# Splitting the transposes that add x to the middle over two row tiles

## The edit

The transposes of x at the middle (L323 of before) are cut as those of the output are: a tile of 112 pixels becomes pixels 0 to 63 and 64 to 111, each a transpose of a row tile of its own, and the two that follow one another belong to two different chunks. Four passes go over the chunks (0, 1), (2, 3), (1, 0) and (3, 2). The third and the fourth pass wait until the first and the second have ended, by a new semaphore; ScalarE is told of the first pair of chunks after the third pass and of the second pair after the fourth. The transposes for conv1 are as before.

```diff
 CROSSED = ((0, 1), (2, 3), (1, 0), (3, 2))
 HALF = P // 2
+
+SHARES = (slice(0, HALF), slice(HALF, TILE))
...
+        mid_half = sem("mid_half")
         mid_filled = sem("mid_filled")
...
-                for c in range(CHUNKS):
+                for k, cs in enumerate(CROSSED):
+                    if k >= 2:
+
+                        pe.wait_ge(mid_half, 4 * w + 2 * part + k - 1)
                     for t in range(n):
-                        tr = pe.matmul(ps[:, c, TILE * t:TILE * (t + 1)],
-                                       x_sb[:, uw, first + t, P * c:P * (c + 1)], ident_sb[0:TILE, 0:TILE],
-                                       start=False, stop=True, is_transpose=True, skip_group_check=True)
-                    if c % 2 == 1:
-                        tr.then_inc(mid_filled, 1)
+                        for rows, c in zip(SHARES, cs):
+                            tr = pe.matmul(ps[:, c, TILE * t + rows.start:TILE * t + rows.stop],
+                                           x_sb[rows, uw, first + t, P * c:P * (c + 1)], ident_sb[rows, rows],
+                                           start=False, stop=True, is_transpose=True, skip_group_check=True)
+                    tr.then_inc(mid_half if k < 2 else mid_filled, 1)
```

## The computation

```python
# one block, called twice (L0, L1); bn is a per-channel scale and shift
h = group_conv1x1(x, w1, b1)                       # 512 -> 128 channels, 8 groups
h = jax.nn.relu(bn(h, bn1_g, bn1_b, bn1_m, bn1_v))
h = channel_shuffle(h, G)
h = bn(depthwise3x3(h, dw_w, dw_b), bn2_g, bn2_b, bn2_m, bn2_v)
h = bn(h, bn3_g, bn3_b, bn3_m, bn3_v)
h = bn(group_conv1x1(h, w2, b2), bn4_g, bn4_b, bn4_m, bn4_v)   # 128 -> 512
return jax.nn.relu(x + h)
```

## Baseline

| what | value |
|---|---|
| median of 3 runs | 2087.86 us (2086.93 to 2088.15) |
| profiled execution: its time, its span | 2088.89 us, 2087.1 us |
| TensorE (PE) busy | 1990.0 us, 95% |
| TensorE weight loads (PEld) busy | 1450.1 us, 69% |
| VectorE (DVE) busy | 1974.7 us, 95% |
| ScalarE (ACT) busy | 1703.2 us, 82% |
| mean granted TensorE clock | 0.982 of full speed |
| chain that ended last, by engine | PE 77%, issue 8%, ACT 7%, DVE 4%, DMA 3% |

### Its profile

The page is one execution under the profiler, slowest core; times in us unless marked ns, Lnnn a source line. Parts: engine busy times, 40 slices in busy tenths (PEclk is TensorE's granted clock), DMA queues, the critical chain, the costliest instruction groups (busy, mean ns, idle before and its releaser), DMA issues.

```text
span 2087.1 us, 73606 instructions
## 1 busy us (share of the span) xinstructions
PE 1990.0 (95%) x29730; PEld 1450.1 (69%) x29730; DVE 1974.7 (95%) x2135; ACT 1703.2 (82%) x2307; POOL 554.5 (27%) x1033
## 2 busy tenths in 40 slices
PE   3899999999999999999999999999999999999986
PEld 2567777777677777777777777777777777777765
DVE  4999999999999999999999999999999999999983
ACT  1778888888888888888888888888888888888864
POOL 1222222222222232232222222222222322222221
PEclk7999999999999999999999999999999999999997
DMA  5589999999999999999999999999999999999945
GB/s 129 134 241 261 259 260 263 264 256 259 261 259 260 259 262 262 260 257 262 259 262 258 262 259 262 259 263 256 260 261 260 261 262 260 261 262 257 258 158 161
DMA packets 243579, 518.19 MB, mean 248 GB/s; under 512 B 25984, under 2 KB 26240, under 8 KB 243328
## 3 DMA queue, kind: packets, MB, share of 16 engines
q1 hardware_dynamic: 210560, 411.39, 68.7%
q0 software_dynamic: 32768, 102.83, 18.6%
HBM read 205.84 MB, written 205.52 MB: 197 GB/s over the span
## 4 chain that ended last, share of the span: by engine, by line
PE 77%; issue 8%; ACT 7%; DVE 4%; DMA 3%; POOL 0%; ACTq 0%; SPq 0%; DVEq 0%
PE ps L323 17%; PE ps L301 16%; PE ps L355 11%; PE ps L315 11%; PE ps L345 9%; ACT out_sb L453 7%; PE ps L291 7%; PE ps L338 5%; DVE acc_sb L615 3%; DMA q_sb<-acc_sb 2%; PE ps L319 2%; POOL q_sb L242 0%; DMA x_sb<-x 0%; ACT h_sb L422 0%; PE ps L278 0%
## 5 line engine op out<-in xcount | busy, mean ns | idle before, releaser
L615 DVE SCALAR_TENSOR_TENSOR acc_sb<-h_sb,taps_sb,acc_sb 128x784 f32<-128x784 f32 x2048 | 1950.0, 1031 | 66.8 <-ACT h_sb L422 60.7
L242 POOL DMA_DIRECT2D q_sb<-acc_sb x1024 | 547.5, 537 | 1511.7 <-DVE acc_sb L615 1486.6
L453 ACT ACTIVATE out_sb<-ps 112x1024 f32<-112x1024 f32 (+1 forms) x512 | 441.4, 914 | 210.4 <-PE ps L355 210.4
L442 ACT ACTIVATE mid_sb<-ps 128x896 f32<-128x896 f32 (+1 forms) x512 | 394.7, 822 | 99.0 <-PE ps L323 99.0
L323 PEld LDWEIGHTS ps<-ident_sb,x_sb 112*128 112x128 f32 x3584 | 351.6, 143 | 105.5 <-issue 105.5
L291 PE MATMUL ps<-ident_sb,x_sb 112*128 112x112 f32 x3584 | 395.7, 262 | 11.3 <-DMA x_sb<-x 9.1
L323 PE MATMUL ps<-ident_sb,x_sb 112*128 112x112 f32 x3584 | 405.7, 265 | 0.0
L412 ACT COPY xt_sb<-ps 128x896 f32<-128x896 f32 (+1 forms) x512 | 392.7, 829 | 11.3 <-PE ps L291 10.9
L291 PEld LDWEIGHTS ps<-ident_sb,x_sb 112*128 112x128 f32 x3584 | 353.6, 142 | 23.5 <-issue 13.6
L422 ACT ACTIVATE h_sb<-ps,shift_c 128x448 f32<-128x448 f32 (+1 forms) x512 | 274.0, 591 | 35.7 <-PE ps L301 34.3
L315 PE MATMUL ps<-q_sb,w_sb 32*128 32x448 f32 (+1 forms) x2048 | 242.5, 541 | 42.8 <-ACT out_sb L453 20.9
(11 more groups left out here) (62 smaller groups left out, 220.1 us busy)
## 6 DMA issues: line engine op xcount, KB each, us to landing
x_sb<-x SPq DMA_DIRECT2D x128, 896.0 KB, 6.3
out<-out_sb SPq DMA_DIRECT2D x128, 896.0 KB, 4.9
q_sb<-acc_sb POOLq DMA_DIRECT2D x1024, 98.0 KB, 4.0
x_sb<-x SPq DMA_DIRECT2D x128, 672.0 KB, 7.3
out<-out_sb SPq DMA_DIRECT2D x128, 672.0 KB, 4.9
out_sb<-w SPq DMA_DIRECT2D x1, 128.0 KB, 6.3
ident_sb<-ident SPq DMA_DIRECT2D x1, 64.0 KB, 2.2
out_sb<-w SPq DMA_DIRECT2D x4, 16.0 KB, 5.2
```

The source lines that it names most:

```text
L242: nc.gpsimd.dma_start(q_sb[n][QUAD * r:QUAD * (r + 1), slot, :], src).then_inc(q_moved[n][slot], 16)
L442: nc.scalar.activation(mid_sb[:, uw, 2 * pair:2 * pair + 2, a:b], ps[:, 2 * pair:2 * pair + 2, 0:b - a], ACT.Relu).then_inc(mid_ready, 1)
L453: nc.scalar.activation(dst.rearrange("p t (r c) -> p r t c", c=P), src, ACT.Relu).then_inc(o_ready, 1)
L615: nc.vector.scalar_tensor_tensor(out=total, in0=window, scalar=taps_sb[:, n, k:k + 1], in1=total, op0=ALU.mult, op1=ALU.add).then_inc(taps ...
```

## Timing with the edit

The kernel now needs 1.5% less time.

The changed kernel took 2056.16 us (median of 4 runs, 2050.66 to 2057.22), against 2087.39 us before: a ratio of 0.9849, 95% interval 0.9827 to 0.9872. It is 31 us faster.

What follows compares the result with a forecast made beforehand. TensorE was taken to set the pace, with VectorE right behind and the limit after the change. Its waits, 0.022 of some 2000 steady us, allow 45 us at most; about 40 expected off 2087.39 gives 2048 us, range 2036 to 2068.

Steps and rivals of the forecast that it cites:

- The halves run side by side: Transposes of x at the middle: halves come one per 33 ns as at the output, two in 67 ns.
- The saving on TensorE was 113 us by the prediction: Middle transposes: 31 ns saved per whole one, 113 us in all, 0.88 us a step (0.50 and 0.38 by part).
- ScalarE starts no earlier on the first pair: Middle, part of 16: three quarters of about 1.05 us is as late as half of 1.54; ScalarE still ends at 1009.46.
- 0.30 us to gain in the larger part and up to 0.38 in the smaller: Output's first matmul can come 0.30 us earlier in the part of 16; the part of 12 gives up to 0.38.
- VectorE's 0.35: Of a step of about 15.6 us, no more than about 0.35 us can go before VectorE is the limit.
- VectorE becomes the limit: VectorE's taps, 15.23 us a step, would bound the changed kernel; gain 45 us at most, about 40 expected.
- Slower if the halves do not overlap, about 2105 us: Middle: a pair still costs 98 ns, first pair handed over 0.39 us later, step grows 0.1 to 0.2 us; slower 0.07.

## Afterwards

### Why the prediction was right in its time and partly wrong in its reason

**The main cause.** The changed kernel is 31 us faster (2087.39 to 2056.16 us) by two effects of opposite sign. The halves, running side by side on two row tiles, make the transposes at the middle shorter; but the crossed passes complete the first pair of chunks after three quarters of the work, no longer after half. The second effect alone, with whole transposes and the chunks in the order 0, 2, 1, 3, cost 32 us (2118.75 us, against 2086.62 for the kernel before measured beside it). From there to the changed kernel is the first effect, 63 us. These 63 us agree with the weight loads of one step: they shrink by 0.44 us in the larger part (1.54 to 1.10) and by 0.24 in the smaller (1.16 to 0.92), and three quarters of that, 0.51 us a step or 65 us in 128 steps, lies ahead of the hand-over to ScalarE. The step gets shorter until the banks that the middle and the output share are passed on without slack (15.26 us a step with VectorE's work made lighter); VectorE's own 15.22 us lie right below that.

**The halves run side by side: right.** The prediction took 33 ns a half from the output's transposes, which are cut in the same way. They cost 36. With the same halves ordered so that neighbours nearly always share a row tile, one cost 58 ns and the kernel took 2177.52 us, so the overlap is the cause. The Trainium skill says in "TensorEngine Tiling (Array Packing)", Tiling Modes, Key Properties, that different tiles can load weights and multiply in parallel. The trace agrees: 34 ns a half in crossed order and 58 in a row.

**The saving on TensorE was 113 us by the prediction: it was 92.** The 3 ns more for each of 7168 halves make up that difference (351.6 to 259.2 us of weight loads); why a half costs 3 ns more here than at the output is open. It did not set the time, since most of the 92 us did not come through anyway.

**ScalarE starts no earlier on the first pair: right, and worth more than the prediction made of it.** In the larger part ScalarE begins 1.12 us after the first weight load, as before (1.11); in the smaller part 0.91 us after, where it was 0.83. What the change could gain is therefore the slack that lay behind ScalarE. Here is that slack of the smaller part in the timeline of the kernel before:

```profile
1015.88 1.35 ACT L442 ACTIVATE mid_sb<-ps 128x672 f32<-128x672 f32 x2 [0.21 <-PE ps L323]
...
1017.50 0.18 PEld L338 LDWEIGHTS ps<-bias_wide,ones_rows 32*112 32x112 f32 x4
```

ScalarE ends at 1017.23, 0.27 us before the output's first weight load at 1017.50.

**This is the step that failed: 0.30 us to gain in the larger part and up to 0.38 in the smaller, together more than VectorE's 0.35.** In the larger part the prediction counted the whole distance from ScalarE's end to the next matmul, but 0.14 us of it remain as the time to pass the bank on (1008.37 to 1008.51 in the trace after). In the smaller part it counted TensorE's saving and not the slack, which is 0.27 with 0.05 remaining, and the hand-over there became 0.08 later. That leaves 0.16 + 0.22 - 0.08 = 0.30 us a step, an estimate of 38 us at most. The mean step fell by 31/128 = 0.24 us. A part of the rest may lie in TensorE's new waits for the moved depthwise sums (9.8 us in 1000, where before they were 0.8). With VectorE's work made lighter these waits fell to 1.4 us in 1000, and the kernel became 4 us faster in all, so they are worth no more than that; what is left is open.

**VectorE becomes the limit: not so by itself.** Its taps take 15.22 us a step and it waits for only 5.4 us in 1000, so that it looks like the only limit. But with one of the eight taps of each convolution worked out for one row of 14, which takes away 184 us of its work, the changed kernel still took 2051.76 us, and its mean step from 500 to 1500 us was 15.26 us instead of 15.30: the loop of TensorE filling four PSUM banks and ScalarE emptying them takes that long alone. With VectorE lightened in this way and ScalarE emptying only half of the middle the time fell to 2012.12 us. From the 15.55 us of the step before, the loop left 0.29 us to gain and VectorE 0.33. The prediction had only the second of these limits, and that the two lie so close together is luck: it is why the forecast came out near. The Trainium skill says in "TensorEngine Tiling (Array Packing)", Performance Considerations, PSUM Bottleneck, that tiling speeds up TensorE but not the copy out of PSUM, which may become the bottleneck after a fourfold speedup. The runs agree, at a smaller speedup: with VectorE lightened, shortening that copy gave 40 us (2051.76 to 2012.12).

**Slower if the halves do not overlap, about 2105 us: the mechanism exists, but its size was off.** With the overlap taken away by the order of the halves the kernel took 2177.52 us, since a half alone costs 58 ns and not the 49 of its share. The late hand-over was priced too low as well: with whole transposes it cost 0.25 us a step (2118.75 us), where the prediction had 0.1 to 0.2.

The measured time lies 8 us above the forecast of 2048 us and within its range; the gain was 31 us where 40 were expected.

### What to carry to other kernels

When a faster stage shares PSUM banks with another, follow one turn of the loop (fill, empty, fill, empty) in the timeline and count the time between the end of an emptying and the next fill; only what exceeds the passing-on time can be gained, and where the new order moves the point at which the first bank is handed over, price that move by itself. An engine that is busy almost all of the time need not be the only limit: take some of its work away, and if the step stays as long, another limit lies right beside it. The split over row tiles paid here only where halves of different tiles followed closely on one another.

### What was unexpected of the hardware

A half of 64 rows and one of 48, each run among halves of its own row tile, take 117 ns together, more than the 98 ns of the whole transpose of 112 rows. Cutting the rows does not shorten a weight load by much: one of a half lasts 140 ns in the mean, alternating or in a row, and one of a whole transpose 143, so that the gain is in the overlap. And the order need not alternate at each instruction: with four halves of one tile followed by four of the other, a half cost 37 ns, almost the 34 of strict alternation, while with 16 in a row it cost 58. How far ahead the second tile can start was not measured.
